# Node ordering joined with the first projection, and the last sparse layer's routing joined with the last graph layer

## What was changed

Three parts are joined or moved. `order_phase` and the projection `qkv` become one `front_phase`: norms of the groups stand between VectorE's ordering steps, TensorE's products run in the same phase, ScalarE evicts them and issues their stores, and the edge gather comes behind the ordering on GpSimd, with all five markings behind it. `slab_phase` is gone: `sparse_moe_phase` takes the slab layer into its first part, sums slabs on TensorE with a group's transposes, router products and counts between them, and keeps x on the chip. The slab buffers are 3 (5 before); the experts' second weights `wc` lie in the same memory and are loaded after the last slab, one semaphore per expert. All loads and the stores of x as the base of the output are on the sync engine's queue, in the order of the diff. In the attention phase the plan's table `past` now lies in the memory of the gather buffers and is float32 (bfloat16 before).

```diff
+def front_phase(...):                                     # was order_phase, then projection_phase("qkv")
             def _(sp):
                 sp.dma_start(ends[:], across(ends_dram, EDGE_ROWS)).then_inc(ends_loaded, 16)
+                load(0)
+                sp.dma_start(ident[:], a["ident"]).then_inc(const_loaded, 16)
+                for at, m in enumerate((a["L0_gnn_Wk"], a["L0_gnn_Wv"], a["L0_gnn_Wq"])):
+                    sp.dma_start(w[:, :, at * F:(at + 1) * F], m.rearrange("(k p) n -> p k n", p=P)).then_inc(const_loaded, 16)
+                load(1)
...
             def _(pool):
...
                 pool.partition_all_reduce(most[:], degf[:], P, bass.bass_isa.ReduceOp.max).then_inc(most_ready, 1)
+                gather_edges(pool)
...
             def _(pe):
+                turn(0)
+                for g in range(GROUPS):
+                    pe.wait_ge(xT_ready, g + 1)
+                    if g == 2:
+                        next_starts()
+                    product(g, 0)
+                    product(g, 1)
+                    if g == 2:
+                        count_classes()
+                    if g + 1 < GROUPS:
+                        turn(g + 1)
+                    for t in range(2, GROUP):
+                        product(g, t)
...
             def _(dve):
...
+                measure(0)
                 for g in range(GROUPS):
...
                     dve.drain().then_inc(row_ready, 1)
+                    if g in (0, 1, 3):
+                        scale(min(g, 2))
+                    if g in (0, 2):
+                        measure(g // 2 + 1)
...
+                measure(3)
+                scale(3)
+                measure(4)
                 dve.wait_ge(perm_loaded, 16)
...
                 dve.wait_ge(done, 1)
+                scale(4)
+                for g in range(GROUPS):
+                    mark_unused(dve, g)

 # sparse_moe_phase, with slab=(hw, weight_slabs, bias)
+            slabs = s.sb("slabs", [P, SLABS, TILES * P])       # SLABS = 3
+            wc = slabs[:].rearrange("p s n -> p (s n)")[:, 0:Ex * KC * F].rearrange("p (e k f) -> p e k f", e=Ex, k=KC)
             def _(sp):
+                def load_slab(j):
+                    if j >= SLABS:
+                        sp.wait_ge(slab_summed, j - SLABS + 1)
+                    sp.dma_start(slabs[:, j % SLABS, :], weight_slabs[j, :, :]).then_inc(slab_loaded[j % SLABS], 16)
+                if slab:
+                    sp.dma_start(hw[:], hw_dram.rearrange("(k p) n -> p k n", p=P)).then_inc(hw_loaded, 16)
+                    load_slab(0)
+                    sp.dma_start(slab_bc[:], across(slab_bias, F)).then_inc(slab_bias_loaded, 16)
                 sp.dma_start(x[:, tiles_of(0), :], rows(x_dram, 0, GROUP * P)).then_inc(x_loaded[0], 16)
+                if slab:
+                    load_slab(1)
+                    load_slab(2)
                 for to, of in consts:
                     sp.dma_start(to, of, allow_slow_non_contiguous=True).then_inc(const_loaded, 16)
                 for g in range(1, GROUPS):
                     sp.dma_start(x[:, tiles_of(g), :], rows(x_dram, g, GROUP * P)).then_inc(x_loaded[g], 16)
+                if slab:
+                    load_slab(3)
                 for to, of in weights:
                     sp.dma_start(to, of, allow_slow_non_contiguous=True).then_inc(weights_loaded, 16)
+                if slab:
+                    for j in range(4, TILES):
+                        load_slab(j)
+                        if j % GROUP == 3 and j > GROUP:
+                            g = j // GROUP - 1
+                            sp.wait_ge(base_ready, GROUP * (g + 1))
+                            store_base(g)
+                    sp.wait_ge(slab_summed, TILES)
+                for e in range(Ex):
+                    sp.dma_start(wc[:, e], w3[e].rearrange("(k p) n -> p k n", p=P)).then_inc(late_loaded[e], 16)
...
             def _(pe):
                 pe.wait_ge(const_loaded, 16 * len(consts))
                 pe.wait_ge(pool_set, 1)
+                def sum_slab(j):
+                    pe.wait_ge(slab_loaded[j % SLABS], 16 * (j // SLABS + 1))
+                    if j >= 2:
+                        pe.wait_ge(value_ready, j - 1)
+                    for b in range(TILES):
+                        last = nc.tensor.matmul(pA[j % 2][:, 0:F], slabs[:, j % SLABS, b * P:(b + 1) * P], hw[:, b, :],
+                                                start=(b == 0), stop=(b == TILES - 1))
+                    last.then_inc(slab_summed, 1)
+                if slab:
+                    pe.wait_ge(hw_loaded, 16)
+                    for j in range(TILES):
+                        sum_slab(j)
+                        g = j // GROUP - 1
+                        if g >= 0:
+                            if j % GROUP == 1:
+                                turn_group(g)
+                            elif j % GROUP == 2:
+                                route_group(g)
+                            elif j % GROUP == 3:
+                                count_group(g)
+                    turn_group(GROUPS - 1)
+                    route_group(GROUPS - 1)
+                    count_group(GROUPS - 1)
...
             def _(dve):
+                def take_slab(j):
+                    if j % GROUP == 0:
+                        dve.wait_ge(x_loaded[j // GROUP], 16)
+                    dve.wait_ge(slab_summed, j + 1)
+                    dve.tensor_tensor(value[:], pA[j % 2][:, 0:F], slab_bc[:], ALU.add).then_inc(value_ready, 1)
+                    dve.drain()
+                    dve.scalar_tensor_tensor(x[:, j, :], value[:], 0.0, x[:, j, :], ALU.max, ALU.add)
+                    dve.drain().then_inc(base_ready, 1)
+                if slab:
+                    for j in range(TILES):
+                        take_slab(j)
+                        g = j // GROUP - 1
+                        if g >= 0 and j % GROUP == 1:
+                            choose(g)
+                        elif g >= 0 and j % GROUP == 2:
+                            put(g)
+                        elif j % GROUP == GROUP - 1:
+                            norm(j // GROUP)
+                    choose(GROUPS - 1)
+                    put(GROUPS - 1)
```

More of the change, by code:

```diff
@@ L690 @@
 REGION = NP + PAIR
+SLABS = 3
 ROW = F + 4
@@ L697, in sparse_moe_phase @@
 def sparse_moe_phase(nc, name, ident_dram, before_dram, x_dram, out_dram, sorted_dram, router, gate, w1, act_1, b1,
-                     w2, b2, w3, b3, inner_norm=None):
+                     w2, b2, w3, b3, inner_norm=None, slab=None):
     Ex, _, H = w1.shape
@@ L721, in sparse_moe_phase @@
         wb = s.sb("wb", [P, Ex, 2, F]) if deep else None
-        wc = s.sb("wc", [P, Ex, KC, F])
+        if slab:
+            hw_dram, weight_slabs, slab_bias = slab
+            hw = s.sb("hw", [P, TILES, F])
+            slabs = s.sb("slabs", [P, SLABS, TILES * P])
+            slab_bc = s.sb("slab_bc", [P, F])
+            value = s.sb("value", [P, F])
+            wc = slabs[:].rearrange("p s n -> p (s n)")[:, 0:Ex * KC * F].rearrange("p (e k f) -> p e k f", e=Ex, k=KC)
+        else:
+            wc = s.sb("wc", [P, Ex, KC, F])[:]
         bc = s.sb("bc", [P, Ex, F])
@@ L802, in sparse_moe_phase @@
         weights_loaded = s.sem("weights_loaded")
+        weights_used = s.sem("weights_used")
+        late_loaded = [s.sem(f"late_loaded{e}") for e in range(Ex)]
+        hw_loaded = s.sem("hw_loaded")
+        slab_bias_loaded = s.sem("slab_bias_loaded")
+        slab_loaded = [s.sem(f"slab_loaded{k}") for k in range(SLABS)]
+        slab_summed = s.sem("slab_summed")
+        base_ready = s.sem("base_ready")
+        value_ready = s.sem("value_ready")
         zero_set = s.sem("zero_set")
@@ L845, in sparse_moe_phase @@
         weights += [(wb[:, e], w2[e].rearrange("(k p) n -> p k n", p=P)) for e in range(Ex)] if deep else []
-        weights += [(wc[:, e], w3[e].rearrange("(k p) n -> p k n", p=P)) for e in range(Ex)]
         weights += [(bc[:].rearrange("p e f -> p (e f)"), across(b3.rearrange("e f -> (e f)"), Ex * F))]
@@ L851, in tiles_of, with blocks_of @@
             return slice(g * GROUP, (g + 1) * GROUP)
-        def blocks_of(eng, run):
+        def blocks_of(eng, run, loaded=None):
             for e in range(Ex):
+                if loaded:
+                    eng.wait_ge(loaded[e], 16)
+                    eng.sem_inc(weights_used, 1)
                 first = eng.value_load(first_block[0:1, e:e + 1], min_val=0, max_val=BLOCKS - 1)
@@ L867, in _, with store_base @@
             def _(sp):
+                def store_base(g):
+                    sp.dma_start(rows(out_dram, g, GROUP * P), x[:, tiles_of(g), :]).then_inc(base_stored, 16)
+                def load_slab(j):
[6 more added lines that the diff above has]
+                    sp.dma_start(slab_bc[:], across(slab_bias, F)).then_inc(slab_bias_loaded, 16)
```

(172 more changed lines are left out.)

512 lines of the change are left out of this document (312 added, 200 removed).

## The program it belongs to

```python
x = x + _L0_gnn_ref(_layernorm(x, axis=-1), edge_attr_8, Wq, Wk, Wv, Wo, src, dst)   # first layer
#   q = n @ Wq.T, k = n @ Wk.T, v = n @ Wv.T; softmax over the edges of each dst
...
def _L3_gnn_ref(h, sym_norm, W, b, src, dst):
    hw = jnp.matmul(h, W)
    msg = hw[src] * sym_norm[:, None]
    agg = jax.ops.segment_sum(msg, dst, num_segments=n_nodes)
    return jax.nn.relu(agg + b)

def _L3_ffn_ref(x, gamma, beta, Wr, br, W1, b1, W2, b2):     # E = 8 experts, top 2
    xn = (x - mu) * jax.lax.rsqrt(var + EPS) * gamma + beta
    logits = jnp.einsum('bsd,de->bse', xn, Wr) + br
    top_vals, top_idx = jax.lax.top_k(logits, K)
    w = jax.nn.softmax(top_vals, axis=-1)
    ...
    for e in range(E):
        h = jax.nn.gelu(jnp.einsum('bsd,dh->bsh', xn, W1[e]) + b1[e], approximate=False)
        y_e = jnp.einsum('bsh,hd->bsd', h, W2[e]) + b2[e]
        y = y + y_e * w_full[..., e, None]
    return y
x = x + _L3_gnn_ref(_layernorm(x, axis=-1), edge_weight, W, b, src, dst)
x = x + _L3_ffn_ref(_layernorm(x, axis=-1)[None], gamma, beta, Wr, br, W1, b1, W2, b2)[0]
```

## Baseline

| what | before |
|---|---|
| time, median of 3 (range) | 4888.41 us (4874.57 to 4890.95) |
| profiled execution, its span | 4882.7 us, 4881.2 us |
| PE, DVE, ACT, POOL busy | 63%, 50%, 24%, 29% |
| mean granted TensorE clock | 0.82 |
| data moved | 622.82 MB, 128 GB/s |
| slab products, line 2563 | 1250, 271.5 us, 380 ns each |

### Profiler output for the unedited kernel

How to read it: one execution, slowest core, us unless ns; L and a number is a source line. 1 busy time by engine, 2 the same in 40 slices (tenths; PEclk the granted TensorE clock), 3 DMA queues, 4 the chain that set the end, 5 groups by cost and what they waited for, 6 DMA issues and landing times. The chain is left out here.

```text
span 4881.2 us, 51878 instructions
## 1 busy us (share of the span) xinstructions
PE 3065.0 (63%) x15437; PEld 2526.8 (52%) x15437; DVE 2452.4 (50%) x4206; ACT 1152.6 (24%) x2456; POOL 1422.9 (29%) x1393
## 2 busy tenths in 40 slices
PE   0614444443444445485788855999958985697298
PEld 0403333332333334364688854777747874586287
DVE  5435555555655654443799973111135665102533
ACT  0001111111111111121255532333314541000132
POOL 4175555555555552444420000000000000000433
PEclk9857677777777777698899986999978996898599
DMA  1455565555555655244343353000037433544233
GB/s 36 153 154 155 162 172 167 169 166 165 165 165 165 173 170 180 98 68 85 114 186 161 163 200 104 11 11 11 5 93 153 142 115 106 218 168 156 104 62 55
DMA packets 299928, 622.82 MB, mean 128 GB/s; under 512 B 52700, under 2 KB 205792, under 8 KB 289856
## 3 DMA queue, kind: packets, MB, share of 16 engines
q0 software_dynamic: 105584, 294.01, 22.4%
q1 hardware_dynamic: 179856, 245.82, 14.8%
q10 hardware_dynamic: 14400, 81.93, 5.2%
HBM read 444.01 MB, written 180.23 MB: 128 GB/s over the span
## 5 line engine op out<-in xcount | busy, mean ns | idle before, releaser
L1728 PE MATMUL gnn_p_msg<-gnn_msg,gnn_ident 128*128 128x264 f32 x2088 | 668.4, 490 | 953.0 <-issue 738.9
L1728 PEld LDWEIGHTS gnn_p_msg<-gnn_msg,gnn_ident 128*128 128x128 f32 x2088 | 506.5, 248 | 1114.9 <-issue 764.2
L1672 POOL DMA_INDIRECT gnn_got<-kv,gnn_index x928 | 879.5, 948 | 661.6 <-DVE gnn_msg L1787 383.0
L2168 PE MATMUL tables_p_pair<-tables_spread,tables_hot 128*128 128x100 f32 x3328 | 395.4, 278 | 18.7 <-DVE tables_spread L2142 16.5
L2168 PEld LDWEIGHTS tables_p_pair<-tables_spread,tables_hot 128*128 128x128 f32 x3328 | 380.6, 192 | 33.1 <-DVE tables_spread L2142 29.4
L1793 DVE TENSOR_TENSOR gnn_msg<-gnn_p_msg,gnn_keep 128x264 f32<-128x264 f32 x116 | 49.6, 428 | 547.1 <-DMA edges<-in_edges,perm 455.6
L2449 PE MATMUL gnn_p_sum<-gnn_hs,gnn_edge 128*128 x2500 | 288.0, 278 | 32.6 <-DVE gnn_edge L2479 32.5
L2449 PEld LDWEIGHTS gnn_p_sum<-gnn_hs,gnn_edge 128*128 128x128 f32 x2500 | 285.3, 194 | 36.6 <-issue 35.9
L1776 DVE TENSOR_TENSOR gnn_prod<-gnn_got,gnn_p_q 128x2048 f32<-128x2048 f32 x116 | 265.4, 2288 | 69.2 <-issue 39.2
L2563 PE MATMUL gnn_p_sum<-gnn_h,gnn_slab 128*128 128x256 f32 x1250 | 271.5, 380 | 34.7 <-DMA gnn_h<-hw 34.7
L683 DVE SCALAR_TENSOR_TENSOR ffn_acc<-ffn_pC,ffn_gates,ffn_acc 128x256 f32<-128x256 f32 x200 | 88.9, 480 | 395.5 <-PE ffn_pC L567 395.5
(11 more groups left out here) (410 smaller groups left out, 4749.4 us busy)
## 6 DMA issues: line engine op xcount, KB each, us to landing
weight_table<-tables_weight_slab SPq DMA_DIRECT2D x13, 3200.0 KB
count_table<-tables_count_row SPq DMA_DIRECT2D x13, 3200.0 KB
gnn_slab<-weight_table ACTq DMA_DIRECT2D x25, 1600.0 KB
gnn_cell<-count_table ACTq DMA_DIRECT2D x50, 576.0 KB, 3.8
state<-gnn_out SPq DMA_DIRECT2D x116, 136.0 KB
ffn_xs<-by_expert SPq DMA_DIRECT2D x60, 260.0 KB, 3.4
gnn_got<-kv,gnn_index POOLq DMA_INDIRECT x928
ffn_x<-x SPq DMA_DIRECT2D x20, 640.0 KB
```

Of the source, the lines that this page charges most:

```text
L1672: pool.indirect_dma_start(out=got[k][:, r, :], out_offset=None, in_=kv_dram, in_offset=rows_at(index[k][:, r:r + 1])).then_inc(gathered[k] ...
L1728: last = nc.tensor.matmul(p_msg[v][:, 0:MSG], ident[:], msg[v][:, r].rearrange("p h d -> p (h d)"), start=(r == 0), stop=(r == R))
L2168: last = nc.tensor.matmul(at, hot[c % AHEAD][:, r, :], spread[c % AHEAD][:, r, :], start=True, stop=True)
```

## Measured

New time over old: 0.9674, so faster.

The changed kernel takes 4725.9 us (median of 8, 4714.78 to 4734.67) against 4886.63 us (median of 8, 4874.57 to 4894.12): 160.7 us less, ratio 0.9674, 95% interval 0.9659 to 0.9689. The profiled execution took 4717.23 us, its span is 4715.7 us.

A forecast was written before the change was run, and what follows sets the result against it. It held neither place limited by one engine: an ordering chain in front, TensorE's slab products then routing at the back. Savings of 75 and net 55 us, together 130 of 4888, gave 4758 us, range 4715 to 4815.

The forecast's parts named there:

- the front: Node ordering and first projection joined: attention starts at about 172 instead of 247.15 us, 75 us less.
- the back: Slab layer and last sparse layer: routing of four groups moves under the slab products, net 55 us less.
- half of a loss of 155 us: Half the slab layer's growth if slab loads fail to keep up; given as reason for the range's upper part.
- The way behind the last slab: From last slab to first expert product: about 70 us left where 162 stood, 92 saved.
- A later start of the slab products, 12 us,: Start of the slab layer: constants queue behind hw, x and three slabs, costing 12 us.
- A stall of 7 us behind the first weights: Slab layer: 4.2 MB of first weights stand ahead of slab 4 with only three buffers, one stall of 7 us.
- Routing inside TensorE's chain, 18 us,: Slab layer: transposes and router products within TensorE's chain cost about 18 us.
- The strongest way to the other side,: Slab loads on one queue with three buffers fall behind, 17 us per slab instead of 10.8: 155 us more, 4913 us.
- The ordering was delayed: Front: three measurings and scalings inside the ordering, partly hidden behind the gather of keys, add 11 us.
- I had let the gather follow at once: Front: edge gather starts at about 121 instead of 123.0 us, its last issue at 152.
- the rest of the stage: Front, after the last edge transfer's issue at 152: landing, last marking and phase's end bring attention to about 172.

## Looking back

### Why the prediction was right, and where its terms were off

**The cause.** The kernel is faster by 160.7 us because two chains of small steps now run beside work that another engine had to do anyway. The norms and products of the first projection run inside the node ordering, and attention starts 65.8 us earlier; with this part alone the kernel took 4815.6 us, 66.1 us less than before. The routing of four of five groups of the last sparse layer runs beneath the products of the last graph layer; with this part alone it took 4797.0 us, 84.7 us less. With the phases joined but the routing left behind the slabs, it took 4801.6 us, 76 us more than the change: it is the overlap that pays, and hardly the join.

**The direction and the place** were forecast rightly, and so was the time in its range (4758, 4715 to 4815, against 4725.9). The likeliest value was 32 us too high, and that it missed by so little is in part luck, since larger errors cancel: the front was forecast at 75 us and gave 66; the back at 55 (92 saved behind the last slab, less 18, 12 and 7) and gave 91 (105 saved, less 16, and the start 1.6 sooner). Another 8.5 us fell away between the two, in code that is all but unchanged and without a known cause. The upper end of the range was also not what its reason gives: half of a loss of 155 us added to 4758 is 4836, not 4815.

**The way behind the last slab** was forecast to shrink from 162 to 70 us; it shrank to 56.9. I had taken the durations of before for the part that stays. But there the plan of blocks (VectorE's small steps between the last choice of experts and the first expert product) took 21.0 us, and after the change 5.2. The reason is GpSimd's indirect scatters of rows to the sorted order: before, 15 scatters of a row of 30 without a pause had been issued when the plan began, and the row ran on beside most of it; now the plan begins together with a row of 10. With the scatters held until the last slab, and all else as changed, 50 stood in a row, the plan took 25.2 us again and the kernel 4759.8 us, 33.9 us more. So part of the back's gain, 15.8 us in the plan, is that scatters, too, have moved beneath the slabs. This the forecast did not see.

**A later start of the slab products, 12 us,** was forecast since constants queue behind hw (the layer's input rows), x and three slabs. The products start 1.6 us sooner (28.4 us after the first load, 30.0 before). I had put the memory at about 200 GB/s, from slices of 122 us that mix busy and idle stretches; in the stretch itself it moved 374 GB/s before and 350 after, with the transfer engines 95% and 97% busy. The Trainium skill, "Trainium Architecture — The Big Picture", section "What this means for kernel authors", gives a memory bandwidth of about 360 GB/s per core; the trace agrees. There was also as much to wait for before: hw (3.3 MB) had shared the engines with five slabs on a second queue (8.2 MB), where now hw, three slabs and x's first group, 8.9 MB, and small constants come first.

**A stall of 7 us behind the first weights** was forecast for the same low rate. There was none: the first seven slabs ran in 78.05 us without a hole. With two buffers instead of three the stall showed, about 6 us, and the chain was 293.6 us instead of 288.0.

**Routing inside TensorE's chain, 18 us,** cost 15.9 us.

**The strongest way to the other side,** slabs late at 17 us each because of one queue and fewer buffers, did not happen and was not near: even with two buffers, a load having 10.8 us to land in, the kernel took 4726.2 us. Nor did the place of x's stores matter: with all of them behind the slabs it took 4728.4 us.

**The front,** forecast 75 us, gave 65.8; three terms were larger than forecast and one smaller. The ordering was delayed by 16.9 us (VectorE reads the sorted records, perm, at 123.70 instead of 106.80), not 11. Of this, 12.8 us are the key gather. The forecast hid part of the norms behind it, but hardly anything could hide: before, VectorE needed 6.0 us for a group's rows and GpSimd 6.3 us for its five transfers. Another 3.7 us are the landing of the last keys, beside which the joined projection now stores 1.9 MB; that these stores cause it is read from the trace and tested by no run. Second, GpSimd stood idle for 7.65 us between its reduction and the first instruction of the gather; I had let the gather follow at once, though the kernel before has 8.37 us before the same instruction, and it began at 133.66 instead of 121. Third, the 25 edge transfers, begun 1.25 us apart before, took 39.6 us to the last instead of 30.3, nearly all of it in four transfers of 2.8 to 3.6 us, each beside a marking of records by VectorE. Against these the rest of the stage, for which I had left 20 us, took 8.1.

### What to carry to other kernels

Count what is left behind a joined stage from the dependent steps, not from how long they took in the old neighbourhood: 21 us of plan became 5 when the scatters in front of it had gone elsewhere. Take a memory rate for an estimate from the stretch where the transfer engines are busy, never from a coarse average; here 19 us of delays were forecast from such an average, and none came. And where a phase ends on a chain of small steps, look first for a long stretch of another engine, earlier, in which the first four fifths of it can run.

### What the runs showed of the hardware

VectorE's small dependent steps slow down when GpSimd has been issuing indirect scatters without a pause. With the scatters of all groups held until the last slab, 50 stood in a row; regular gaps appear at 4453 us, 27 us after the first and behind 21 of them, come at nearly every following step, and last as long as the scatters do (to 4490 us). In the kernel before, and in the one with routing left behind the slabs, regular gaps begin after 14 scatters of a row of 30. With 10 in a row, beginning just as the plan does, there are almost none. So a row of some length was there each time, but no run gives a limit. With 50 in a row the transfers moved only about 107 GB/s in that stretch, so it isn't the memory's rate. What holds the engine back is not shown by any run here and stays open.

An indirect transfer on GpSimd and a two-operand step of VectorE get in each other's way: the transfer issued at 144.20 us took 3.54 us, beside a marking of 2.82 us that had begun at 144.09, where its neighbours take 0.95. The three others of such length (2.87 us at 153.05, 2.81 at 163.74, 3.57 at 166.85) each began within 0.9 us of a marking, too, and each ended 0.8 us after it. The Trainium skill, "SBUF — State Buffer", section "SBUF: two separate sides", says that the port pair shared by the two engines goes to whichever comes first for its whole instruction while the other blocks, among others when the VectorE step has two inputs in SBUF and the GpSimd instruction reads SBUF; these rows agree. By the same rule a marking joined to a gather lengthens it, by 9 us for the four here, which the forecast left out.

GpSimd stood idle for 7.65 us between the reduction over partitions and the IOTA behind it, with nothing to wait for that the profile shows. In the kernel before 8.37 us stood before the same IOTA, although a memset lay between it and the reduction. What fills this time is not shown.
